# A four-layer graph network on one core: counting only tile ends in setup, another order in layer 3's attention loop, and layer 1's row sums on VectorE

## The chip, the cores and the metric

The kernel runs on one core of one Trainium2 chip. The metric is the device time of one execution in microseconds (us), the median over three executions. The engines are TensorE (PE; its weight loads are shown as PEld and overlap its matmuls), VectorE (DVE), ScalarE (ACT), GpSimd (POOL), and SyncE (SP), which here issues most transfers. Each engine works through its own list of instructions in order, and they wait for each other on semaphores.

## What is computed

A graph of N = 12,500 nodes and E = 200,000 edges, the edges sorted by their destination. A node's feature row has 160 numbers: 64 scalars and 32 vectors of three components. Layers 0 and 2 are graph convolutions, layers 1 and 3 are attention layers over each node's incoming edges. For an edge from `src` to `dst`, layer 3 computes, cut to what matters:

```
ms = src_s[edge_src] + dst_s[edge_dst]; mv = src_v[edge_src] + dst_v[edge_dst]
h  = silu(ln(edge_scalars @ rw1 + rb1)); h = silu(ln(h @ rw2 + rb2)); w = h @ rw3 + roff
ds = [w1*ms, w4*(mv . Y1)/sqrt3]
dv = [(w2*ms) Y1, w3*mv, w5*(mv x Y1)/sqrt2]
ls, lv = ds @ lin_ws + lin_bs, dv @ lin_wv          # alpha (8 heads x 8), value scalars, value vectors
a  = sum_k smooth_leaky(alpha) * alpha_dot          # one logit for each head
a  = softmax of a over the edges with the same dst
out[dst] = sum of value * a; then a projection, a second norm and a feed-forward part
```

Layer 1 has the same shape with four heads, a gate, and a second tensor product ahead of its values. After each edge phase a node phase reads the sums of each node, projects them, adds them to the node's row, and writes the tables that the next edge phase gathers from.

## The kernel before

**Sizes.** Edges are padded to T = 1,568 tiles of 128; nodes to NT = 98 tiles of 128. An edge loop handles G = 4 tiles a round, S = 392 rounds. The phases run one after the other: `setup`, `node_phase` 0, `edge_conv` 0, a small `carry_phase`, `node_phase` 1, `edge_attention` 1, and so on to `node_phase` 4.

**How the order is written.** Each engine has a hand-written list of stages with lags, passed to `rounds()` (L72). In turn i of an engine's loop, each stage of the list is done for round i minus its lag. `wait(engine, steps, r, name)` waits until another engine (or the same one) has done the named step of round r. So an engine's order inside a turn is the order of its list, and everything behind a waiting instruction waits too.

**Setup.** SP issues nine loads. DVE waits for all of them, splits every edge's destination into `hi` (its node tile) and `lo` (its place in that tile) over 128x1568 numbers (L244 and the two after it), makes `chain` (L250) and the penalties `pen` that mark where a run of equal destinations ends, which SP stores to DRAM. Then follow 392 rounds of `hots` (L258 to L270): two one-hot matrices for four edge tiles, which PE multiplies and accumulates in `count` (L310), so that `counts[lo, hi]` is the number of edges of each node. Their prefix sums give for each node the row of its last edge, `e.last`, and the row of its carry from an earlier tile, `e.carry`, which node phases 1 to 4 use as gather indices. At the end one row `-BIG` is stored behind the penalties (L223), and every store is waited for.

**Node phase 0** makes layer 0's tables: per tile of nodes DVE takes mean and variance, POOL takes a power for the inverse root (L1952) and one small product (L1954), ACT normalises, PE turns the tile with the identity (L2062, L2063) and multiplies (L2072, L2074), ACT copies (L2179 to L2191), DVE updates the node rows (L2381, L2383).

**The attention loop of layers 1 and 3.** `fetch` (POOL, L1067) issues eight indirect gathers a round, one for each tile of the source and of the destination table, into `row`. `add_rows` adds the two into `m`: in layer 1 on POOL (L1086), in layer 3 on DVE (L1523). ACT's `wrap` copies 64 columns of `m` behind its end for the cross product. DVE's `product_a` makes the products of vectors (L1533 to L1538), `product_b` scales them with the radial weights `w` and combines them into `x1`, `x2`, `x3` (L1551 to L1565). The stages of layer 3, with their lags:

- PE: `weights` (lag 4, L1171), `ex` (lag 6, L1203), `turn` (lag 5, L1127: turns x1, x2, x3), `maps_al` (lag 5, L1242: alpha), `zt` (lag 1, L1158), `maps_at` (lag 5, L1262: the logits), `z` (lag 0, L1142), `maps_sv` (lag 5, L1229, L1234, L1235: values), `sums` (lag 6, L1223: sums over equal destinations)
- ACT: `exps` (L1333), `wrap`, `spread`, `turn` (L1314: copies what PE turned), `bends` (L1387), `silu` (L1303, L1307), `squares` (L1291), `joint`, `same_dst`
- DVE: `scaled`, `product_a` (lag 4), `joint` (lag 6, L1585 to L1591: values times weights of attention), `bends` (lag 5, L1596: smooth leaky ReLU on alpha), `product_b` (lag 4), `hidden` (L1515), `variance` (L1493, L1495), `add_rows` (lag 3, L1523), `shifts` (lag 5, L1641: logits against the run's maximum)
- POOL: `fetch` (lag 3), `power` (L1091)

In this list `product_b` waits for the radial weights, and it writes single buffers, which `turn` of the round before must have read:

```
if not L1:
    wait(dve, PW, r, "w")
if not early(r, 1):
    wait(dve, PX, r - 1, "x3")
```

`maps_at` waits for DVE's `bends`, `bends` for ACT's, `sums` and DVE's `shifts` come behind. In layer 1 PE's and DVE's orders are longer, and are left as they are by the change, but for `add_rows`. The functions that the change touches, as they stand before it:

Of the kernel before, what the change touches and what calls it, by code (L numbers as in the profile page):

```python
# [23 lines left out]
BF16 = mybir.dt.bfloat16  # L24
# [5 lines left out]
P = 128  # L30
# [4 lines left out]
G = 4  # L35
# [87 lines left out]
def setup(nc, ctx, d):  # L123
# [34 lines left out]
    with ExitStack() as loc:  # L158
# [9 lines left out]
        RW = EP // P  # L168
        iota = tmp("iota", [P, P])
        hi_i = tmp("hi_i", [P, T], I32)  # L170
        hi = tmp("hi", [P, T])
        lo = tmp("lo", [P, T])
        is_lo = tmp("is_lo", [P, 2, G, P], BF16)
        is_hi = tmp("is_hi", [P, 2, G, NT], BF16)
# [7 lines left out]
        end = tmp("end", [P, NT])  # L182
        beg = tmp("beg", [P, NT])
        has = tmp("has", [P, NT])
        w0 = tmp("w0", [P, NT])
        w1 = tmp("w1", [P, NT])
        til = tmp("til", [P, NT])
        til_i = tmp("til_i", [P, NT], I32)
# [4 lines left out]
        loaded, stored = sem("loaded"), sem("stored")  # L193
# [6 lines left out]
        def _(sp):  # L200
            load_blocks(sp, loaded, [
# [20 lines left out]
            sp.wait_ge(ready, 3)  # L222
            sp.dma_start(e.pens[EP:EP + P].rearrange("(a f) -> a f", a=1), tri[0:1, :]).then_inc(stored, 16)  # L223
# [15 lines left out]

        @block.vector  # L240
        def _(dve):
            dve.wait_ge(loaded, 9 * 16)
            dve.wait_ge(consts, 6)
            nc.vector.tensor_scalar(hi_i[:, :], e.dst[:, :], 7, None, ALU.logical_shift_right).then_inc(vec, 1)  # L244
# [15 lines left out]
            def hots(r, b, n):  # L260
                if not early(r):
                    dve.wait_ge(counted, r - 1)
                nc.vector.tensor_tensor(is_lo[:, b], iota[:, :].unsqueeze(1).to_broadcast([P, G, P]),
                                        lo[:, bass.ds(r * G, G)].unsqueeze(2).to_broadcast([P, G, P]),
                                        ALU.is_equal).then_inc(hot, 1)
                nc.vector.tensor_tensor(is_hi[:, b], iota[:, 0:NT].unsqueeze(1).to_broadcast([P, G, NT]),
                                        hi[:, bass.ds(r * G, G)].unsqueeze(2).to_broadcast([P, G, NT]),
                                        ALU.is_equal).then_inc(hot, 1)
# [8 lines left out]

# [8 lines left out]
            nc.vector.tensor_scalar(w0[:, :], end[:, :], float(-1 - ZERO_ROW), None, ALU.add).then_inc(vec, 1)
            dve.wait_ge(vec, 13)
            nc.vector.tensor_tensor(w0[:, :], w0[:, :], has[:, :], ALU.mult).then_inc(vec, 1)
            dve.wait_ge(vec, 14)
            nc.vector.tensor_scalar(e.last[:, :], w0[:, :], float(ZERO_ROW), None, ALU.add).then_inc(vec, 1)  # L290
            dve.wait_ge(vec, 15)

            nc.vector.tensor_scalar(til_i[:, :], e.last[:, :], 7, None, ALU.logical_shift_right).then_inc(vec, 1)
            dve.wait_ge(vec, 16)
            nc.vector.tensor_copy(til[:, :], til_i[:, :]).then_inc(vec, 1)
            dve.wait_ge(vec, 17)

            nc.vector.scalar_tensor_tensor(out=w1[:, :], in0=til[:, :], scalar=float(P), in1=beg[:, :],
                                           op0=ALU.mult, op1=ALU.is_gt).then_inc(vec, 1)
            dve.wait_ge(vec, 18)  # L300
            nc.vector.tensor_tensor(w1[:, :], w1[:, :], has[:, :], ALU.mult).then_inc(vec, 1)
            dve.wait_ge(vec, 19)
            nc.vector.scalar_tensor_tensor(out=w0[:, :], in0=til[:, :], scalar=float(-ZERO_CARRY), in1=w1[:, :],
                                           op0=ALU.add, op1=ALU.mult).then_inc(vec, 1)
            dve.wait_ge(vec, 20)
            nc.vector.tensor_scalar(e.carry[:, :], w0[:, :], float(ZERO_CARRY), None, ALU.add).then_inc(vec, 1)
            dve.wait_ge(vec, 21)
            nc.vector.memset(tri[0:1, :], -BIG).then_inc(ready, 1)

        @block.tensor  # L310
        def _(pe):
            def count(r, b, n):
                pe.wait_ge(hot, 2 * r + 2)
                for g in range(G):
                    first = isinstance(r, int) and r == 0 and g == 0
                    final = isinstance(r, int) and r == S - 1 and g == G - 1
                    mm = nc.tensor.matmul(counts[:, 0:NT], is_lo[:, b, g], is_hi[:, b, g],
                                          start=first, stop=final)
                mm.then_inc(counted, 1)
# [500 lines left out]
def edge_attention(nc, e, d, layer):  # L820
# [19 lines left out]
    with ExitStack() as loc:  # L840
# [223 lines left out]
        def _(pool):  # L1064
# [15 lines left out]
            def add_rows(r, b, n):  # L1080

                pool.wait_ge(rows_in[b], 32 * G * (n + 1))
                if not early(r):
                    wait(pool, VP, r - 2, "vs")
                pool.nop(nofuse=True)
                nc.gpsimd.tensor_tensor(m[:, b, :, 0:W], row[:, b, 0], row[:, b, 1], ALU.add).then_inc(KM.sem, 1)  # L1086

# [9 lines left out]
            stages = [(fetch, LP - 2), (add_rows, LP - 1)] if L1 else [(fetch, LP - 2), (power, 0)]  # L1097
# [6 lines left out]
        def _(pe):  # L1104
# [160 lines left out]
            def maps2(r, b, n):  # L1265
                wait(pe, AZ, r, "x3")
                if not early(r, 1):
# [7 lines left out]
                   [(weights, LW), (ex, LE), (turn, LT), (maps_al, LT), (zt, 1), (maps_at, LT),  # L1275
                    (z, 0), (maps_sv, LT), (sums, LJ)], S, extra=((zt, z), 2) if not L1 else ((), 0))

        @block.scalar
        def _(act):
# [120 lines left out]
            def halves(r, b, n):  # L1400
                if not early(r, 1):
# [7 lines left out]
                   [(exps, LE), (wrap, LP), (spread, LJ), (turn, LT), (bends, LT), (silu, 1), (squares, 0),  # L1409
                    (joint, LJ), (same_dst, LJ - 1)], S, extra=((silu, squares), 2) if not L1 else ((), 0))  # L1410

        @block.vector
        def _(dve):
# [213 lines left out]
            def shifts(r, b, n):  # L1627
# [8 lines left out]
                if not early(r):  # L1636
# [29 lines left out]
def node_phase(nc, e, d, layer):  # L1666
# [20 lines left out]
    with ExitStack() as loc:  # L1687
# [32 lines left out]
        if ffn:  # L1720
# [23 lines left out]
            ps_g = ps("ps_g", [P, 512])  # L1744
        if opens:
# [185 lines left out]
        def _(pool):  # L1931
# [54 lines left out]
        def _(pe):  # L1986
# [89 lines left out]
            def warm(r, p, k):  # L2076

                for _ in range(4 if p == 0 else 1):
# [6 lines left out]
                   ([(warm, 0)] if join and inner else []), NT, RB)  # L2085

# [127 lines left out]
        def _(dve):  # L2214
# [157 lines left out]
            def store_tables(r, p, k):  # L2372
# [17 lines left out]
                else:  # L2390
# [81 lines left out]
```

## Time and profile before

| | us |
|---|---|
| median of three executions | 18921.55 |
| least and greatest of them | 18896.64 to 18934.07 |
| the profiled execution, its own time | 18927.58 |
| its span (first to last instruction) | 18925.9 |
| PE busy in the span | 15308.6 (81%) |
| DVE busy | 15149.4 (80%) |
| POOL busy | 12776.9 (68%) |
| ACT busy | 10265.7 (54%) |

Times within the span count from its start. Setup runs from 0 to 483.20, node phase 0 from there to 690, layer 1's edge loop from 3441 to 8882, layer 2's from 9536 to 11830, layer 3's from 12442 to 18240. Busy time is an average over stages with different limits; a change in one stage is to be read from that stage. The clock given for a stretch is the one that the throttle granted to TensorE: 1.00 is 2.4 GHz, 0.50 is 1.2 GHz, and anything between is a mean over time at these two.

### The profile page before, as it was taken

How to read it: one execution, taken by the hardware profiler on the slowest of the kernel's cores; microseconds unless marked ns; L12 is line 12 of the kernel's file. 1: busy time of each engine (PE TensorE's matmuls, PEld its weight loads, DVE VectorE, ACT ScalarE, POOL GpSimd, SP SyncE). 2: the span in 40 equal slices, each digit the busy share in tenths (PEclk: the TensorE clock that was granted, in tenths of full speed). 3: DMA queues.
4: the chain of work that ended last, by engine and by line, in shares of the span. 5: the costliest groups of instructions: out<-in, count | busy, mean ns of one | idle time of the engine just before them, and what ended most of it. 6: DMA issues, size and time to landing. Idle time of an engine off the chain costs nothing. (4 is left out here: it accounts for less than half of the span.)

```text
span 18925.9 us, 407357 instructions
## 1 busy us (share of the span) xinstructions
PE 15308.6 (81%) x94843; PEld 12310.7 (65%) x94843; DVE 15149.4 (80%) x37017; ACT 10265.7 (54%) x26963; POOL 12776.9 (68%) x11958
## 2 busy tenths in 40 slices
PE   4899987899999999998655655768888888888867
PEld 2555555688888888887455555456766676667655
DVE  9688874799999999998677777477777777777767
ACT  0444444566776676665355555445555555555545
POOL 0577766777777777775577777556666667666645
PEclk9899998999999999999577777889999989999988
DMA  0599983433333333333378888333333333333323
GB/s 36 149 264 262 263 242 104 91 98 98 98 98 97 98 98 98 97 98 78 70 217 239 240 242 238 87 91 100 97 100 100 99 97 101 100 100 98 100 73 61
DMA packets 2142800, 2421.92 MB, mean 128 GB/s; under 512 B 311506, under 2 KB 1680567, under 8 KB 2142199
## 3 DMA queue, kind: packets, MB, share of 16 engines
q1 hardware_dynamic: 1622006, 1379.54, 23.7%
q0 software_dynamic: 520576, 1040.31, 23.1%
q14 instruction: 182, 1.48, 0.0%
q8 instruction: 36, 0.59, 0.0%
HBM read 1623.88 MB, written 794.75 MB: 128 GB/s over the span
## 5 line engine op out<-in xcount | busy, mean ns | idle before, releaser
L644 POOL DMA_INDIRECT edge_row<-table_src,setup_src_cols x3136 | 3424.8, 1092 | 955.5 <-issue 857.7
L1076 POOL DMA_INDIRECT edge_row<-table_src,setup_src_cols x3136 | 3175.1, 1012 | 1180.0 <-issue 868.1
L1076 POOL DMA_INDIRECT edge_row<-table_dst,setup_dst_cols x3136 | 3198.2, 1020 | 955.6 <-issue 955.0
L691 PE MATMUL edge_ps_a<-edge_msg,edge_same 128*128 128x384 f32 (+1 forms) x6272 | 1978.3, 445 | 1076.4 <-DVE edge_msg L814 758.0
L691 PEld LDWEIGHTS edge_ps_a<-edge_msg,edge_same 128*128 128x128 f32 x6272 | 1191.9, 222 | 1718.3 <-issue 1012.9
L720 ACT COPY edge_out<-edge_ps_a 128x384 f32<-128x384 f32 (+1 forms) x2352 | 1050.2, 462 | 930.9 <-PE edge_ps_a L691 924.9
L1091 POOL TENSOR_TENSOR edge_rs<-edge_ve,setup_minus_half 128x8 f32<-128x8 f32 (+1 forms) x394 | 897.5, 2278 | 956.9 <-DVE edge_ve L1495 956.6
L1366 ACT COPY edge_out<-edge_ring 128x328 f32<-128x328 f32 (+1 forms) x1568 | 677.7, 432 | 1518.8 <-PE edge_ring L1223 1444.3
L1234 PE MATMUL edge_ps_v<-edge_w_v,edge_x2t 128*128 128x64 f32 x6272 | 1318.4, 295 | 23.1 <-DVE edge_msg L1591 10.0
L1235 PE MATMUL edge_ps_v<-edge_w_v,edge_x3t 128*128 128x64 f32 x6272 | 1318.2, 295 | 0.0
L1223 PE MATMUL edge_ring<-edge_msg,edge_same 128*128 128x164 f32 (+1 forms) x6272 | 1279.5, 342 | 26.7 <-DVE edge_msg L1591 5.7
L1127 PE MATMUL edge_ring<-setup_ident,edge_x 128*128 128x128 f32 x6272 | 968.2, 277 | 313.6 <-ACT edge_x1t L1314 313.5
L1223 PEld LDWEIGHTS edge_ring<-edge_msg,edge_same 128*128 128x128 f32 x6272 | 1018.9, 209 | 138.1 <-ACT edge_z3t L1314 117.9
L1234 PEld LDWEIGHTS edge_ps_v<-edge_w_v,edge_x2t 128*128 128x128 f32 x6272 | 1054.3, 211 | 46.3 <-DVE edge_msg L1591 37.3
L1235 PEld LDWEIGHTS edge_ps_v<-edge_w_v,edge_x3t 128*128 128x128 f32 x6272 | 1055.2, 211 | 0.0
L1127 PEld LDWEIGHTS edge_ring<-setup_ident,edge_x 128*128 128x128 f32 x6272 | 699.1, 142 | 477.3 <-issue 477.3
L1536 DVE TENSOR_TENSOR edge_t<-edge_m,setup_ea_cols 128x384 f32<-128x384 f32 x784 | 440.2, 562 | 686.2 <-ACT edge_m L1319 686.2
L797 DVE TENSOR_TENSOR edge_u<-edge_row,setup_ea_cols 128x1024 f32<-128x1024 f32 x392 | 480.9, 1227 | 546.1 <-DMA edge_row<-table_src,setup_src_cols 527.5
L1086 POOL TENSOR_TENSOR edge_m<-edge_row 128x640 f32<-128x640 f32 x392 | 740.9, 1890 | 231.0 <-issue 211.1
L711 ACT ACTIVATE edge_sig<-edge_ps_w 128x640 f32<-128x640 f32 x392 | 275.6, 703 | 1044.4 <-PE edge_ps_w L676 841.3
L1242 PE MATMUL edge_ps_l<-edge_x1t,edge_w_al 128*128 128x512 f32 (+1 forms) x1568 | 834.2, 614 | 5.3 <-DVE edge_arg L1641 4.4
L676 PE MATMUL edge_ps_w<-edge_w_rad,edge_feat 128*128 128x160 f32 x3136 | 712.5, 390 | 13.4 <-DMA edge_feat<-in_ea_rows 13.4
(402 smaller groups left out, 45922.8 us busy)
## 6 DMA issues: line engine op xcount, KB each, us to landing
edge_dst_b<-in_dst_rows SPq DMA_DIRECT2D x1568, 256.0 KB, 4.9
edge_rows<-edge_out SPq DMA_DIRECT2D x784, 384.0 KB
edge_rows<-edge_out SPq DMA_DIRECT2D x392, 352.0 KB
edge_rows<-edge_out SPq DMA_DIRECT2D x392, 336.0 KB, 4.2
edge_rows<-edge_out SPq DMA_DIRECT2D x392, 320.0 KB, 3.9
edge_row<-table_src,setup_src_cols POOLq DMA_INDIRECT x6272, 4.8
edge_feat<-in_ea_rows SPq DMA_DIRECT2D x392, 130.0 KB
edge_pen<-resets SPq DMA_DIRECT2D x3136, 16.1 KB
```

What stands on the lines that cost most here:

```text
L644: pool.indirect_dma_start(row[:, p, g, :], None, e.tsrc[layer], bass.IndirectOffsetOnAxis(ap=e.src[:, t:t + 1], axis=0))\
L676: mm = nc.tensor.matmul(ps_w[:, b, g, 0:(192 if L0 else W)], lhs, w_b[:, :] if L0 else w_a[:, :], start=True, stop=True)
L691: mm = nc.tensor.matmul(ps_a[:, bank, 0:MW], same[:, b, g], msg[:, b, g], start=True, stop=True)
L720: nc.scalar.copy(out[:, b, per * u:per * u + per], ps_a[:, at[0]:at[-1] + 1, 0:MW])\
L1076: pool.indirect_dma_start(row[:, b, k, g, :], None, table, bass.IndirectOffsetOnAxis(ap=cols[:, t:t + 1], axis=0))\
L1086: nc.gpsimd.tensor_tensor(m[:, b, :, 0:W], row[:, b, 0], row[:, b, 1], ALU.add).then_inc(KM.sem, 1)
L1091: nc.gpsimd.tensor_tensor(rs[:, k0:k1, :].rearrange("p k g -> p (k g)"), ve[:, k0:k1, :].rearrange("p k g -> p (k g)"), e.mhalf[:, 0:G * ( ...
L1127: t = tp(ring[i][:, g * P:(g + 1) * P], a2[:, g, P * (k - 1):P * k], e.ident[:, :])
L1223: t = mm(bank[:, 256 * g:256 * g + MW], same[:, b, 2 * k + g], msg[:, b, 2 * k + g], start=True, stop=True)
L1234: mm(ps_v[:, g, 0:64], xt[:, g * P:(g + 1) * P], wv[:, 0, :], start=True, stop=True)
L1235: t = mm(ps_v[:, g, 64:128], yt[:, g * P:(g + 1) * P], wv[:, 1, :], start=True, stop=True)
L1242: mm(ps_l[0:P if L1 else C0, :], w_al[:, :], x1t[:, :], start=True, stop=True).then_inc(PM.sem, 1)
```

## The change

It has three parts.

1. **Setup.** The 392 rounds of one-hots over all edges go. Of each edge tile only the last edge's destination is looked at: 1,568 numbers, loaded as 112 x 14 by one more transfer of SP, ahead of the nine. DVE makes two one-hots of them, PE multiplies 14 times. Their prefix sums give, for each node n, the number of edge tiles that end at a destination up to n, that is the tile in which the node's last edge lies. **Node phase 0** then gets for each tile of nodes one indirect gather by POOL (`fetch_tile`: the tile of destinations of each node), and two DVE operations (`count_upto`) that count those up to the node. Behind its loop two matmuls and 14 dependent small DVE operations on 128x98 numbers give `e.last` and `e.carry`.
2. **Layer 1.** `add_rows` leaves POOL and is the first stage of DVE's list. The wait for `product_b` of two rounds before goes to ACT's `wrap` as well.
3. **Layer 3.** On PE, `z` comes ahead of `maps_at`. On ACT, `wrap` moves to lag LP - 1 behind `same_dst`, ahead of `joint`. On DVE, `add_rows` moves up behind `scaled`, and `product_b` ahead of `joint` and `bends`.

The diff, cut to its core:

```diff
@@ setup
+            sp.dma_start(tile_end[:, :], d["dst_cols"][P - 1:P, :].rearrange("a (p f) -> (a p) f", p=TP)).then_inc(ends_in, 16)
...
-            rounds(dve, [(hots, 0)], S)
-            dve.wait_ge(counted, S)
+            tt(is_lo[:, :, :], iota[0:TP, :].unsqueeze(1).to_broadcast([TP, TQ, P]),
+               lo[:, :].unsqueeze(2).to_broadcast([TP, TQ, P]), ALU.is_equal).then_inc(hot, 1)
+            tt(is_hi[:, :, :], iota[0:TP, 0:NT].unsqueeze(1).to_broadcast([TP, TQ, NT]),
+               hi[:, :].unsqueeze(2).to_broadcast([TP, TQ, NT]), ALU.is_equal).then_inc(hot, 1)
+            dve.wait_ge(loaded, 9 * 16)
...
+            dve.wait_ge(counted, 1)
...
-            rounds(pe, [(count, 1)], S)
+            pe.wait_ge(hot, 2)
+            for q in range(TQ):
+                mm = nc.tensor.matmul(counts[:, 0:NT], is_lo[:, q], is_hi[:, q], start=q == 0, stop=q == TQ - 1)
@@ edge_attention, POOL
-            def add_rows(r, b, n):
...
-            stages = [(fetch, LP - 2), (add_rows, LP - 1)] if L1 else [(fetch, LP - 2), (power, 0)]
+            stages = [(fetch, LP - 2)] + ([] if L1 else [(power, 0)])
@@ edge_attention, PE, layer 3
-                   [(weights, LW), (ex, LE), (turn, LT), (maps_al, LT), (zt, 1), (maps_at, LT),
-                    (z, 0), (maps_sv, LT), (sums, LJ)], S, extra=((zt, z), 2) if not L1 else ((), 0))
+                   [(weights, LW), (ex, LE), (turn, LT), (maps_al, LT), (zt, 1), (z, 0),
+                    (maps_at, LT), (maps_sv, LT), (sums, LJ)], S, extra=((zt, z), 2) if not L1 else ((), 0))
@@ edge_attention, ACT
                 wait(act, KM, r, "m")
+                if not early(r):
+                    wait(act, VP, r - 2, "vs")
...
-                   [(exps, LE), (wrap, LP), (spread, LJ), (turn, LT), (bends, LT), (silu, 1), (squares, 0),
-                    (joint, LJ), (same_dst, LJ - 1)], S, extra=((silu, squares), 2) if not L1 else ((), 0))
+                   [(exps, LE), (spread, LJ), (turn, LT), (bends, LT), (silu, 1), (squares, 0),
+                    (same_dst, LJ - 1), (wrap, LP - 1), (joint, LJ)], S, extra=((silu, squares), 2) if not L1 else ((), 0))
@@ edge_attention, DVE
-            rounds(dve, [(joint, LJ), (product_a, LP), (product_b, LP), (second, LT), (shifts, LT)]
+            rounds(dve, [(add_rows, LP - 1), (joint, LJ), (product_a, LP), (product_b, LP), (second, LT), (shifts, LT)]
                    if L1 else
-                   [(scaled, 1), (product_a, LP), (joint, LJ), (bends, LT), (product_b, LP),
-                    (hidden, 1), (variance, 0), (add_rows, LP - 1), (shifts, LT)], S,
+                   [(scaled, 1), (add_rows, LP - 1), (product_a, LP), (product_b, LP), (joint, LJ), (bends, LT),
+                    (hidden, 1), (variance, 0), (shifts, LT)], S,
@@ node_phase, layer 0 only
+            def fetch_tile(r):
+                p, k = r % RB, r // RB
+                if k:
+                    wait(pool, NC_, r - RB, "upto")
+                    pool.wait_ge(rows_in[p], 16 * k)
+                pool.indirect_dma_start(trow[:, p, :], None, d["dst_rows"].rearrange("a (t f) -> (a t) f", f=P),
+                                        bass.IndirectOffsetOnAxis(ap=e.carry[:, r:r + 1], axis=0)).then_inc(rows_in[p], 16)
...
+            def count_upto(r, p, k):
+                dve.wait_ge(rows_in[p], 16 * (k + 1))
+                done(tt(upto[:, b, :], trow[:, p, :], node_id[:, bass.ds(r, 1)].to_broadcast([P, P]), ALU.is_le))
+                wait(dve, NC_, r, "upto")
+                done(nc.vector.tensor_reduce(both[:, 1, bass.ds(r, 1)], upto[:, b, :], AX.X, ALU.add))
...
+                mm(ps_b, up[:, :], both[:, :, :], start=True, stop=False)
+                mm(ps_b[:, :, 1:NT], corner[:, :], both[:, :, 0:NT - 1], start=False, stop=True).then_inc(turned, 1)
...
+                link(nc.vector.tensor_copy(both[:, 0, :], e.carry[:, :]))
+                link(nc.vector.tensor_copy(prv[:, :, :], ps_p[:, 0:2 * NT].rearrange("p (a n) -> p a n", a=2)))
...
+                link(ts(e.carry[:, :], w0[:, :], float(ZERO_CARRY), None, ALU.add))
```

## Rows read from the trace of the kernel before

**Rows 1.** Busy time by stage: stretch, length, PE, PEld, DVE, ACT, POOL, clock, DMA share, GB/s
```profile
483.20:690.00 206.80, 157.84 (x578) 112.98 (x578) 106.80 (x487) 122.07 (x483) 80.50 (x199) 0.73 0.12 38
3441.00:8882.00 5441.00, 5092.66 (x39000) 4410.33 (x39000) 5101.77 (x11709) 3796.49 (x10136) 3996.36 (x3501) 1.00 0.37 97
9536.00:11830.00 2294.00, 1359.44 (x6252) 1246.63 (x6251) 1744.87 (x3128) 1235.10 (x3133) 1814.24 (x1561) 0.75 0.83 240
12442.00:18240.00 5798.00, 4824.52 (x32777) 4046.86 (x32776) 4525.95 (x9767) 3083.53 (x7414) 3964.20 (x3508) 0.92 0.37 99
```

**Rows 2.** Timeline of setup: start, length, engine, line, operation, idle before
```profile
42.90 0.98 DVE L244 TENSOR_SCALAR setup_hi_i<-setup_dst_cols 128x1568 int32<-128x1568 int32 x1 [42.90 <-DMA setup_node_attr<-in_attr]
...
46.63 1.78 DVE L250 TENSOR_TENSOR setup_chain<-setup_ends 128x1568 f32<-128x1568 int32 x1
...
55.94 0.55 SPq L219 DMA_DIRECT2D carry_rows<-setup_crow  x2
...
480.84 0.23 SPq L223 DMA_DIRECT2D resets<-setup_tri  x1
```

**Rows 3.** Timeline of a tile of node phase 0
```profile
602.69 0.35 DVE L2381 SCALAR_TENSOR_TENSOR setup_x_nodes<-node_ps_o,setup_node_attr,setup_x_nodes 128x128 f32 x1 [0.93 <-ACT node_tab L2191]
```

**Rows 4.** Timeline of layer 1: VectorE and POOL at one moment
```profile
6012.89 1.96 DVE L1560 TENSOR_TENSOR edge_dot<-edge_dot 128x128 f32<-128x128 f32 x1
...
6013.13 1.56 POOL L1086 TENSOR_TENSOR edge_m<-edge_row 128x640 f32<-128x640 f32 x1
```

**Rows 5.** Timeline of PE in layer 1, one round apart
```profile
5005.19 0.28 PE L1203 MATMUL edge_ps_s<-setup_ident,edge_arg 128*128 128x128 f32 x1
...
5018.90 0.28 PE L1203 MATMUL edge_ps_s<-setup_ident,edge_arg 128*128 128x128 f32 x1
```

**Rows 6.** Timeline of a round of layer 3 at full clock
```profile
14902.37 0.41 DVE L1551 TENSOR_TENSOR edge_x<-edge_m,edge_ps_w 128x256 f32<-128x256 f32 x1
...
14904.17 0.28 DVE L1560 TENSOR_TENSOR edge_dot<-edge_dot 128x128 f32<-128x128 f32 x1
...
14904.78 1.06 PE L1229 MATMUL edge_ps_s<-edge_w_s,edge_x1t 128*128 128x64 f32 x8
...
14904.90 0.95 POOL L1076 DMA_INDIRECT edge_row<-table_dst,setup_dst_cols  x1 [0.31 <-issue]
...
14905.03 0.67 DVE L1515 SCALAR_TENSOR_TENSOR edge_h1t<-edge_th,edge_ring 64x512 f32<-64x512 f32 x1
...
14907.37 0.82 DVE L1523 TENSOR_TENSOR edge_m<-edge_row 128x640 f32<-128x640 f32 x1
...
14907.46 1.36 PE L1223 MATMUL edge_ring<-edge_msg,edge_same 128*128 128x168 f32 x8
...
14908.66 1.68 PE L1171 MATMUL edge_ps_w<-edge_w_rad,edge_h2t 128*128 128x224 f32 x8
...
14911.47 0.30 PE L1203 MATMUL edge_ps_s<-setup_ident,edge_arg 128*128 128x128 f32 x1 [1.14 <-ACT edge_arg L1333]
...
14912.72 0.42 DVE L1585 TENSOR_TENSOR edge_msg<-edge_ps_s,edge_msg 128x256 f32<-128x256 f32 x1
...
14913.08 0.63 PE L1127 MATMUL edge_ring<-setup_ident,edge_x 128*128 128x128 f32 x4 [0.33 <-ACT edge_x1t L1314]
...
14915.51 0.68 DVE L1596 SCALAR_TENSOR_TENSOR edge_bend<-edge_bend,edge_ps_l 64x512 f32<-64x512 f32 x1 [0.73 <-ACT edge_bend L1387]
...
14916.33 0.43 PE L1262 MATMUL edge_ps_l<-edge_bend,edge_w_ad 128*32 128x128 f32 x8 [1.03 <-DVE edge_bend L1596]
```

**Rows 7.** Busy time inside a longer round of layer 3, columns of Rows 1
```profile
15008.40:15015.30 6.90, 6.90 (x32) 6.90 (x32) 5.49 (x12) 1.04 (x2) 3.84 (x3) 0.51 0.06 14
```

**Rows 8.** Timeline of PE in that round
```profile
15008.31 1.76 PE L1229 MATMUL edge_ps_s<-edge_w_s,edge_x1t 128*128 128x64 f32 x8
...
15013.27 2.36 PE L1223 MATMUL edge_ring<-edge_msg,edge_same 128*128 128x168 f32 x8
```

**Rows 9.** Waits in layer 3: us in total, times, longest
```profile
PE edge_ps_l L1262 <- DVE edge_bend L1596: 400.6, 391, 1.6
```

More of the change, by code:

```diff
@@ L168, in setup @@
         RW = EP // P
+        TP, TQ = 112, T // 112
         iota = tmp("iota", [P, P])
[L170 to L174, printed above, removed]
+        tile_end = tmp("tile_end", [TP, TQ], I32)
+        hi_i = tmp("hi_i", [TP, TQ], I32)
+        hi = tmp("hi", [TP, TQ])
+        lo = tmp("lo", [TP, TQ])
+        is_lo = tmp("is_lo", [TP, TQ, P], BF16)
+        is_hi = tmp("is_hi", [TP, TQ, NT], BF16)
         ends = tmp("ends", [P, T + 1], I32)
@@ L177, in setup @@
         pen = tmp("pen", [P, RW])
+        pad = tmp("pad_resets", [1, P])
         tri = tmp("tri", [P, P])
@@ L181, in setup @@
         offs = tmp("offs", [P, NT + 1])
[L182 to L188, printed above, removed]
+        tile_of = tmp("tile_of", [P, NT])
         zrow = tmp("zrow", [P, 3 * P])
@@ L221, in _ @@
                     n += 1
-            sp.wait_ge(ready, 3)
-            sp.dma_start(e.pens[EP:EP + P].rearrange("(a f) -> a f", a=1), tri[0:1, :]).then_inc(stored, 16)
+            sp.dma_start(e.pens[EP:EP + P].rearrange("(a f) -> a f", a=1), pad[:, :]).then_inc(stored, 16)
             sp.wait_ge(stored, 16 * n)
@@ L247, in _ @@
             dve.wait_ge(vec, 2)
-            nc.vector.scalar_tensor_tensor(out=lo[:, :], in0=hi[:, :], scalar=-float(P), in1=e.dst[:, :],
+            nc.vector.scalar_tensor_tensor(out=lo[:, :], in0=hi[:, :], scalar=-float(P), in1=tile_end[:, :],
                                            op0=ALU.mult, op1=ALU.add).then_inc(vec, 1)
-            nc.vector.tensor_tensor(e.chain[:, :], ends[:, 1:T + 1], ends[:, 0:T], ALU.is_equal).then_inc(vec, 1)
-            nc.vector.tensor_tensor(pen[:, :], run[:, 1:RW + 1], run[:, 0:RW], ALU.is_equal).then_inc(vec, 1)
+            dve.wait_ge(vec, 3)
@@ new lines, in _ @@
+            tt(is_lo[:, :, :], iota[0:TP, :].unsqueeze(1).to_broadcast([TP, TQ, P]),
[3 more added lines that the diff above has]
+            dve.wait_ge(loaded, 9 * 16)
+            tt(e.chain[:, :], ends[:, 1:T + 1], ends[:, 0:T], ALU.is_equal).then_inc(vec, 1)
@@ L253, in _ @@
+            tt(pen[:, :], run[:, 1:RW + 1], run[:, 0:RW], ALU.is_equal).then_inc(vec, 1)
             dve.wait_ge(vec, 5)
-            nc.vector.tensor_scalar(pen[:, :], pen[:, :], 2 * BIG, -BIG, ALU.mult, ALU.add).then_inc(ready, 1)
+            ts(pen[:, :], pen[:, :], 2 * BIG, -BIG, ALU.mult, ALU.add).then_inc(ready, 1)
             nc.vector.memset(crow[:, 0:W + 8], 0.0).then_inc(crowed, 1)
             nc.vector.memset(crow[:, W + 8:W + 16], -BIG).then_inc(crowed, 1)
-            dve.wait_ge(crowed, 2)
+            nc.vector.memset(pad[:, :], -BIG).then_inc(crowed, 1)
@@ L258, in _ @@
+            dve.wait_ge(crowed, 3)
             nc.vector.memset(zrow[:, :], 0.0).then_inc(ready, 1)
[L260 to L268, printed above, removed]
@@ L280, in _ @@
             dve.wait_ge(vec, 9)
-            nc.vector.tensor_tensor(end[:, :], sums[:, P:P + NT], offs[:, 0:NT], ALU.add).then_inc(vec, 1)
-            nc.vector.tensor_scalar(has[:, :], cnt[:, :], 0.0, None, ALU.is_gt).then_inc(vec, 1)
+            tt(tile_of[:, :], sums[:, P:P + NT], offs[:, 0:NT], ALU.add).then_inc(vec, 1)
+            dve.wait_ge(vec, 10)
+            ts(tile_of[:, :], tile_of[:, :], float(T - 1), None, ALU.min).then_inc(vec, 1)
             dve.wait_ge(vec, 11)
-            nc.vector.tensor_tensor(beg[:, :], end[:, :], cnt[:, :], ALU.subtract).then_inc(vec, 1)
@@ L286, in _ @@
[L286 to L308, printed above, removed]
+            nc.vector.tensor_copy(e.carry[:, :], tile_of[:, :]).then_inc(vec, 1)
@@ L310, in _ @@
         @block.tensor
         def _(pe):
[L312 to L319, printed above, removed]
@@ L1078, in fetch @@
                             .then_inc(rows_in[b], 16)
-            def add_rows(r, b, n):
[L1082 to L1086, printed above, removed]
             def power(q, b, n):
@@ L1744, in node_phase @@
             ps_g = ps("ps_g", [P, 512])
+        if layer == 0:
+            trow = tmp("tile_row", [P, RB, P], I32)
+            upto = tmp("upto", [P, 2, P])
+            both = tmp("tile_and_count", [P, 2, NT])
+            prv = tmp("previous", [P, 2, NT])
+            node_id = tmp("node_id", [P, NT])
+            up = tmp("up", [P, P])
+            corner = tmp("corner", [P, P])
+            end, beg, has, w0, w1, til = (tmp(n, [P, NT]) for n in ("end", "beg", "has", "w0", "w1", "til"))
+            til_i = tmp("til_i", [P, NT], I32)
+            ps_p = ps("ps_previous", [P, 512])
+            rows_in = [e.pool_dma_sem(tag + f"tile_row_in{b}") for b in range(RB)]
+            masks = sem("masks")
+            NC_ = Steps(sem("vec_counts"), ["upto", "cnt"])
+            turned, fin = sem("pe_previous"), sem("vec_last_rows")
         if opens:
@@ L2085, in _ @@
                    ([(warm, 0)] if join and inner else []), NT, RB)
+            if layer == 0:
+                pe.wait_ge(masks, 5)
+                pe.wait_ge(fin, 1)
+                wait(pe, NC_, NT - 1, "cnt")
+                ps_b = ps_p[:, 0:2 * NT].rearrange("p (a n) -> p a n", a=2)
+                mm(ps_b, up[:, :], both[:, :, :], start=True, stop=False)
+                mm(ps_b[:, :, 1:NT], corner[:, :], both[:, :, 0:NT - 1], start=False, stop=True).then_inc(turned, 1)
         @block.scalar
@@ L2236, in counted @@
                 return done
+            def count_upto(r, p, k):
+                b, n = pair(r, p, k)
+                done = counted(NC_)
+                dve.wait_ge(rows_in[p], 16 * (k + 1))
+                if early(r, 1):
+                    dve.wait_ge(masks, 5)
+                if not early(r):
+                    wait(dve, NC_, r - 2, "cnt")
+                done(tt(upto[:, b, :], trow[:, p, :], node_id[:, bass.ds(r, 1)].to_broadcast([P, P]), ALU.is_le))
+                wait(dve, NC_, r, "upto")
+                dve.nop(nofuse=True)
+                done(nc.vector.tensor_reduce(both[:, 1, bass.ds(r, 1)], upto[:, b, :], AX.X, ALU.add))
             def factors(r, p, k):
```

40 lines of the change are left out of this document (36 added, 4 removed).

## The prediction

> **What bounds the kernel now.** I read the profile by stages, since each engine's share over the whole span mixes stages with different limits. First the table of busy time by stage [rows 1]: the two attention loops take 5441 and 5798 us of the 18926, so 391 rounds take 13.92 us each in layer 1 and 14.83 in layer 3. In layer 1 PE is busy 94% of the time at a granted clock of 1.00, in layer 3 83% at 0.92. That is what the reader is to see first: layer 3 spends part of its time at 1.2 GHz, layer 1 none. The two stages with less busy PEs, node phase 0 (76%) and layer 2 (59%), show 0.73 and 0.75. Second, the timeline of setup [rows 2], which is one serial chain on DVE. Third, a round of layer 3 at full clock, instruction by instruction [rows 6], then a longer round [rows 7, 8] and the waits of PE [rows 9].
>
> **The profiled execution** took 18927.6; the median is 6 less. I sum against 18927.6 and take 6 off at the end. About 0.2% (38 us) is what a measurement of this kernel can tell from no change.
>
> **Setup.** Before, DVE starts at 42.90, when the last load has landed, works 3.73 us to L250 at 46.63, and SP's last of the early stores is issued at 55.94 for 0.55, until 56.49; the next issue is at 480.84 [rows 2]. In between lie only the counting rounds and their prefix sums. They go, and the pad row that was stored last is ready early. The three operations ahead of L250 and the new one-hots are done while the loads still run: the tile ends come with the first transfer. Saved: 480.84 - 56.49 + 3.73 = 428.1. Added: one more issue ahead of the nine loads (0.28, half of the two at 55.94) and one memset (0.28, as L1560 [rows 6]). The prefix sums now run beside the stores. **-427.5.** If the one-hots weren't hidden by the loads they'd cost some us; the bounds are -420 and -428.
>
> **Node phase 0.** A tile takes 206.8/98 = 2.11 us. POOL is busy 80.5/98 = 0.82 of it, DVE 1.09 [rows 1]; DVE waits 0.93 ahead of L2381 [rows 3]. POOL gets one indirect gather per tile, 0.95 us and 0.31 of issue (L1076 [rows 6]): 0.82 + 1.26 = 2.08, which with POOL's waits between its two small operations passes the present round. I take 2.3: (2.30 - 2.11) x 98 = +19. DVE's two operations of 128 columns (0.28 each) fit into its idle 0.93. The 14 chained operations at the end at 0.3 to 0.4 and two matmuls are on the path: +6. **+25**; bounds 0 (gather in the gaps) and +60 (the power for the inverse root waits behind half a gather in every tile).
>
> **Layer 1.** POOL's 128x640 sum and DVE get in each other's way: L1560 takes 1.96 us while L1086 runs beside it for 1.56 [rows 4], against 0.28 undisturbed [rows 6]. DVE is busy 5101.8/391 = 13.05 a round. The sum on DVE costs 0.82 (layer 3's L1523 [rows 6]), and the disturbance, at most 1.68 and by my estimate half of that, goes: 13.05 + 0.82 - 0.8 = 13.1. PE can't go faster than its own work, and two of its L1203 lie 13.71 apart in a round without a long wait [rows 5]. So PE stays the bound: (13.71 - 13.92) x 392 = **-82**. The lower bound is -90. The upper one is the case that DVE's add isn't covered, 0.82 x 392 = +321 (a rival below). No wait of another engine is lengthened: the gathers of the next round but one need `m`'s sum done, and DVE does it first in its turn.
>
> **Layer 3, at full clock.** Before, the loop that closes on itself goes through PE, ACT and DVE, and PE waits in two places: 1.14 ahead of `ex` (L1203) and 1.03 ahead of `maps_at` (L1262), besides 0.33 ahead of the last `turn` (L1127) [rows 6]. After, `product_b` stands ahead of `joint` and `bends`, and it must wait for `turn` of the round before, which PE does in the same turn. So one new chain closes: from `ex` to the end of `turn`, 14911.47 to 14913.71, 2.24; `product_b`, 14902.37 to 14905.03, 2.66; `joint`, 14912.72 to 14914.78 (0.73 ahead of L1596), 2.06; `bends` to `maps_at`, 14915.51 to 14916.33, 0.82; `maps_at` 0.43; `maps_sv` to `sums`, 14904.78 to 14907.46, 2.68; `sums` to `weights` 1.20; `weights` 1.68, then `ex` again [rows 6]. Sum 13.77. A group of matmuls shown at 1.36 is followed after 1.20 (L1223), so some 0.1 to 0.2 comes off twice: 13.5 to 13.8, I take **13.65**. `same_dst` on ACT, which `ex` used to wait behind, now has time. DVE's and POOL's own work stays below it: 4525.95/391 = 11.6, and 3964.2/391 = 10.1 with eight issues of 0.31, 12.6 [rows 1, 6]. Behind the waiting `product_b` on DVE stand `joint`, `bends` and `shifts`, and PE's `maps_at` waits for them.
>
> **Layer 3, the clock.** PE's waits don't go; they are put together. Its work in a full-clock round is about 13.74 - 1.14 - 1.03 - 0.33 = 11.2, so 2.4 us remain to wait in the new one: 0.33 at `turn` and some **2.1 in one piece** ahead of `maps_at`, since `z` now comes before it and nothing stands between. Now its wait there is 1.03 on average and never over 1.6 [rows 9]. The longer rounds of layer 3 begin their half-speed stretch about where `maps_sv` starts: in 15008.40 to 15015.30 PE is busy all the time at clock 0.51 [rows 7]. `maps_sv` and `sums` start 15013.27 - 15008.31 = 4.96 apart there, against 2.68 [rows 8, 6]; `sums` is 2.36 against 1.36, 1.00 more. So a fall costs 2.28 + 1.00 = 3.28 us a round, as these groups lie on the chain. The mean of 14.83 against 13.74 says that (14.83 - 13.74)/3.28 = one round in three, at this price, has one now. The new wait comes just ahead of the same place and is twice as long, and the stages with less busy PEs have the lower clocks [rows 1]. I forecast a fall in nine rounds of ten: 13.65 + 0.9 x 3.28 = 16.6, (16.6 - 14.83) x 392 = **+694**. Bounds: falls in no round, -463; in every one with 13.8, +882.
>
> The trace shows falls in a loop in which no such wait is over 1.6 us. The Trainium skill, in "TensorE: Matmul & The Clock Gate", section "HAM oscillation — how this bites in real kernels", holds that it is long idle gaps between bursts that bring the clock down; by that rule alone a wait of 2.1 wouldn't, every round would take 13.65, and layer 3 would give -463 in place of +694. The trace disagrees, since the clock is 0.92 there with no such gap; the same page's section "A second HAM failure mode: psum-queue depth-cycling" has a kernel whose clock falls through frequent short idles, and with that the trace agrees.
>
> **Sum:** -427.5 + 25 - 82 + 694 = +209.5; 18927.6 + 209.5 - 6 = **19131**.
>
> **The rivals.**
> *A, the forecast (0.50):* a fall in nearly every round. Its own range: falls in three of four rounds at 13.65 (16.11, +502) to every round at 13.8 (+882), with the small parts' bounds 18,935 to 19,370.
> *B (0.17), falls as often as now:* for it speaks that the sum of PE's waits doesn't grow (2.4 against 2.5), so its busy share stays. One in three: 13.65 + 0.33 x 3.28 = 14.73, -39; one in four: 14.47, -141. I take one in four: 18,296.
> *C (0.13), the other side: no fall at all.* The wait ahead of `ex` is gone, and from `maps_at` over `sums`, `weights`, `ex` and `turn` PE works in one stretch of 0.43 + 2.68 + 1.20 + 1.68 + 2.24 = 8.2 us. If it is the two waits close to each other, not one long one, that bring the clock down, 13.65 holds in all rounds: -463, 17,974. This decides as soon as the falls become rarer than (14.83 + 484.5/392 - 13.65)/3.28 = 0.74 of the rounds: below that share the kernel is faster. Against it stand layer 2 and node phase 0.
> *D (0.15), falls in each round but short:* the full clock comes back after half of what it costs now, 1.6 a round: 15.25, +165, 18,602.
> *E (0.05), A with DVE as the bound of layer 1:* +321 in place of -82, 19,530. Against it stands the 0.6 us between 13.1 and 13.71.
> That setup or layer 1 don't do what they say isn't a case: the rounds are out of the program.
>
> **How the numbers follow.** The time is A's. The range from 18,270 to 19,400 takes in A, B and D and leaves out C and E, 0.18. Faster by over 0.2% are B, C and D: 0.45; within it the low edge of A and what lies between D and A: 0.05; slower, A and E: 0.50.
>
> **What would show it.** Setup's span 427 shorter; node phase 0 some 225 to 235 long. Layer 1's L1560 at 0.28 throughout, rounds of 13.7. In layer 3: PE's wait ahead of L1203 gone, that ahead of L1262 at about 2.1, DVE's ahead of L1551 put down to PE's L1127; a granted clock of 0.7 to 0.8 and rounds of 16 to 17. If the clock stays at 0.92 or more, the step from the longer wait to the fall is wrong, and the time with it; if the wait ahead of L1262 is 1 us or the rounds at full clock are not 13.5 to 13.8, the new chain is wrong.

## The result and the profile after

The changed kernel takes 19271.47 us (median of 3, 19252.06 to 19276.87) against 18921.55: it is **slower** by 1.85%, ratio 1.0185, 95% interval 1.0162 to 1.0208, which is clear of no change. The forecast was 19131 with a range to 19400. The profiled execution has a span of 19269.7, 343.8 more than before. Line numbers of the new kernel differ: before's L1203, L1262, L1551, L1596, L1560 are L1157, L1216, L1507, L1552, L1516 here.

Where the time went, from the starts of the first and the last instruction of a kind in each stage (PE's table matmuls for node phase 0, `edge_ps_a` matmuls for the convolutions, `arg` for the attention loops):

| | before | after | difference |
|---|---|---|---|
| first table matmul of node phase 0 | 496.5 | 68.9 | -427.6 (setup) |
| node phase 0, first to last table matmul | 196.7 | 238.7 | +42.0 |
| from there to the first sum of layer 0 | 20.3 | 26.1 | +5.8 |
| layer 0's edge loop | 2084.5 | 2072.0 | -12.5 |
| layer 1's edge loop | 5440.9 | 5384.0 | -56.9 |
| layer 2's edge loop | 2295.8 | 2292.1 | -3.7 |
| layer 3's edge loop | 5792.6 | 6592.4 | +799.8 |

That makes +346.9, and -3.1 lies in the rest. The -12.5 of layer 0 is in an untouched stage and was not followed up; the four kernels of the experiments show 2065 to 2082 for it. Everything hangs on layer 3: 391 rounds of 16.86 us instead of 14.81.

First the stages again, with the columns of [rows 1]:

```profile
57.00:330.00 273.00, 189.91 (x606) 144.38 (x607) 171.85 (x712) 136.05 (x493) 195.50 (x307) 0.96 0.21 61
3064.00:8448.00 5384.00, 5054.23 (x39069) 4397.73 (x39070) 5104.43 (x12105) 3806.96 (x10153) 3140.54 (x3101) 1.00 0.37 98
9085.00:11380.00 2295.00, 1353.30 (x6255) 1240.91 (x6256) 1748.30 (x3135) 1233.59 (x3128) 1807.56 (x1560) 0.76 0.83 240
12000.00:18590.00 6590.00, 5570.42 (x32738) 4906.70 (x32737) 4429.25 (x9746) 3085.76 (x7413) 3756.02 (x3494) 0.80 0.33 87
```

Against [rows 1]: layer 3's clock went from 0.92 to 0.80, layer 1's and layer 2's stayed (1.00; 0.76 against 0.75). PE's busy time in layer 3 grew from 4825 to 5570 us for the same instructions, since they ran longer at half speed. VectorE's hardly moved.

The 0.96 of the first row must not be read as a faster node phase 0. The trace has no record of the clock before 306.6 us, and the row counts what is missing as 1.00 (in the kernel before it is missing until 505.2, so that [rows 1]'s 0.73 is somewhat too high). The table matmuls of node phase 0 tell more, before and after (count | busy us, mean ns):

```profile
L2072 PE MATMUL node_ps_o<-node_w_open,node_h_t 128*128 128x256 f32 x196 | 92.3, 567 | 0.9 <-DVE setup_x_nodes L2383 0.9
```

```profile
L2065 PE MATMUL node_ps_o<-node_w_open,node_h_t 128*128 128x256 f32 x196 | 103.6, 632 | 0.5 <-ACT node_tab L2190 0.5
```

Before, such a matmul takes 0.62 to 0.73 us where the clock is recorded at 0.50, and 0.38 to 0.46 where it is at 1.00. After, 194 of the 196 take 0.63. So PE runs node phase 0 at half speed nearly throughout. The phase isn't longer by that, as POOL sets its pace (below).

Setup, its end (against [rows 2]): VectorE goes on at 43.03, and the pad row is stored at 53.01 instead of 480.84.

```profile
43.03 1.79 DVE L253 TENSOR_TENSOR setup_chain<-setup_ends 128x1568 f32<-128x1568 int32 x1 [36.38 <-DMA setup_node_attr<-in_attr]
...
53.01 0.25 SPq L220 DMA_DIRECT2D resets<-setup_pad_resets  x1
```

Node phase 0, POOL's part of one tile:

```profile
202.10 0.58 POOL L1923 TENSOR_TENSOR node_rs<-node_mv,setup_minus_half 128x1 f32<-128x1 f32 x1
...
202.78 0.27 POOL L1925 TENSOR_SCALAR node_nb<-node_mv,node_rs 128x1 f32<-128x1 f32 x1
...
203.52 1.03 POOL L1959 DMA_INDIRECT node_tile_row<-in_dst_rows,setup_carry_row  x1 [0.47 <-issue]
...
204.59 0.72 POOL L1923 TENSOR_TENSOR node_rs<-node_mv,setup_minus_half 128x1 f32<-128x1 f32 x1
```

Read the starts: the power at 202.10, the product at 202.78, the gather at 203.52 after 0.47 of issue, the next power at 204.59 as soon as the gather's 1.03 are over. POOL never waits for another engine here, and a tile takes 238.7/97 = 2.46 us.

Layer 1, groups by form over its edge loop, first before, then after (count | busy us, mean ns):

```profile
L1560 DVE TENSOR_TENSOR edge_dot<-edge_dot 128x128 f32<-128x128 f32 x390 | 376.6, 966 | 0.0
```

```profile
L1516 DVE TENSOR_TENSOR edge_dot<-edge_dot 128x128 f32<-128x128 f32 x390 | 109.4, 280 | 0.0
```

The disturbance that [rows 4] showed once is gone: the mean falls from 0.97 to 0.28 us. Before, 165 of 392 took 1.9 us in the mean and up to 2.17, and the others 0.28; now none takes over 0.29. PE still waits 170 and 138 us behind ScalarE's copies (157 and 138 before), the 14 us that it waited for VectorE are gone, and nothing else is above 1 us; it is still the bound.

Layer 3, PE's waits (us in total, times, longest), then one round:

```profile
PE edge_ps_l L1216 <- DVE edge_bend L1552: 862.3, 391, 4.6
PE edge_ring L1081 <- ACT edge_x1t L1268: 158.1, 391, 0.5
PE edge_ps_s L1157 <- ACT edge_arg L1289: 0.8, 1, 0.8
```

```profile
14803.86 2.55 PE L1177 MATMUL edge_ring<-edge_msg,edge_same 128*128 128x168 f32 x8
...
14806.20 1.79 PE L1125 MATMUL edge_ps_w<-edge_w_rad,edge_h2t 128*128 128x224 f32 x8
...
14807.83 0.27 PE L1157 MATMUL edge_ps_s<-setup_ident,edge_arg 128*128 128x128 f32 x1
...
14809.57 0.63 PE L1081 MATMUL edge_ring<-setup_ident,edge_x 128*128 128x128 f32 x4 [0.48 <-ACT edge_x1t L1268]
...
14810.24 0.42 DVE L1507 TENSOR_TENSOR edge_x<-edge_m,edge_ps_w 128x256 f32<-128x256 f32 x1 [4.70 <-PE edge_ring L1081]
...
14812.95 0.41 DVE L1541 TENSOR_TENSOR edge_msg<-edge_ps_s,edge_msg 128x256 f32<-128x256 f32 x1
...
14814.92 0.67 DVE L1552 SCALAR_TENSOR_TENSOR edge_bend<-edge_bend,edge_ps_l 64x512 f32<-64x512 f32 x1
...
14815.74 0.43 PE L1216 MATMUL edge_ps_l<-edge_bend,edge_w_ad 128*32 128x128 f32 x8 [2.22 <-DVE edge_bend L1552]
...
14816.10 1.48 PE L1183 MATMUL edge_ps_s<-edge_w_s,edge_x1t 128*128 128x64 f32 x8
```

The wait ahead of L1157 is gone (415 us before, now 0.8), the one ahead of the logits' matmuls L1216 is 862.3/391 = 2.21 us instead of 400.6/391 = 1.02 [rows 9]. `product_b` (L1507) starts when PE's `turn` has ended, after VectorE was idle for 4.70. Then the chain runs as forecast (times from 14800): `product_b` takes 2.71, until 12.95, `joint` 1.97, until 14.92, and `bends` to `maps_at` 0.82, until 15.74. `sums` is shown at 2.55 instead of 1.36 [rows 6]: it runs at half speed.

### The profile page after: what moved, and what is told of

Read it like the earlier page. It is cut to its first block and busy times, and to the rows that moved or that the text cites. A ratio compares the mean times of both kernels' runs of the same rounds, so it can differ in the third digit from the quotient of the medians.

```text
span 19269.7 us, 403371 instructions
## 1 busy us (share of the span) xinstructions
PE 15838.1 (82%) x93293; PEld 13069.8 (68%) x93293; DVE 14694.7 (76%) x36828; ACT 10288.5 (53%) x26963; POOL 11824.4 (61%) x11669
## 5 line engine op out<-in xcount | busy, mean ns | idle before, releaser
L1045 POOL TENSOR_TENSOR edge_rs<-edge_ve,setup_minus_half 128x8 f32<-128x8 f32 (+1 forms) x394 | 652.8, 1657 | 1946.3 <-DVE edge_ve L1451 1946.2
L1177 PE MATMUL edge_ring<-edge_msg,edge_same 128*128 128x164 f32 (+1 forms) x6272 | 1622.4, 411 | 26.0 <-DVE edge_msg L1547 5.7
L1507 DVE TENSOR_TENSOR edge_x<-edge_m,edge_ps_w 128x256 f32<-128x256 f32 x392 | 165.0, 421 | 1817.0 <-PE edge_ring L1081 1811.2
L1189 PE MATMUL edge_ps_v<-edge_w_v,edge_x3t 128*128 128x64 f32 x6272 | 1530.6, 335 | 0.0
L1188 PE MATMUL edge_ps_v<-edge_w_v,edge_x2t 128*128 128x64 f32 x6272 | 1486.5, 327 | 0.1
L1177 PEld LDWEIGHTS edge_ring<-edge_msg,edge_same 128*128 128x128 f32 x6272 | 1323.7, 262 | 138.2 <-ACT edge_z3t L1268 117.2
L1189 PEld LDWEIGHTS edge_ps_v<-edge_w_v,edge_x3t 128*128 128x128 f32 x6272 | 1257.1, 248 | 0.0
L1188 PEld LDWEIGHTS edge_ps_v<-edge_w_v,edge_x2t 128*128 128x128 f32 x6272 | 1222.5, 242 | 0.2 <-DVE edge_msg L1547 0.2
L1216 PE MATMUL edge_ps_l<-edge_bend,edge_w_ad 128*32 128x128 f32 x6272 | 339.1, 287 | 863.9 <-DVE edge_bend L1552 863.9
L1125 PE MATMUL edge_ps_w<-edge_w_rad,edge_h2t 128*128 128x224 f32 x3136 | 964.2, 471 | 3.1 <-DVE edge_h2t L1471 3.1
L1125 PEld LDWEIGHTS edge_ps_w<-edge_w_rad,edge_h2t 128*128 128x128 f32 x3136 | 870.7, 285 | 56.2 <-DVE edge_h2t L1471 3.3
```

Source lines behind the costliest of these rows:

```text
L1045: nc.gpsimd.tensor_tensor(rs[:, k0:k1, :].rearrange("p k g -> p (k g)"), ve[:, k0:k1, :].rearrange("p k g -> p (k g)"), e.mhalf[:, 0:G * ( ...
L1125: t = mm(ps_w[:, g, 0:224], lhs, w_rad[:, :], start=True, stop=True)
L1177: t = mm(bank[:, 256 * g:256 * g + MW], same[:, b, 2 * k + g], msg[:, b, 2 * k + g], start=True, stop=True)
L1188: mm(ps_v[:, g, 0:64], xt[:, g * P:(g + 1) * P], wv[:, 0, :], start=True, stop=True)
L1189: t = mm(ps_v[:, g, 64:128], yt[:, g * P:(g + 1) * P], wv[:, 1, :], start=True, stop=True)
```

## The experiments

All start from the changed kernel, and change layer 3 alone. Their ratios are to the kernel before, whose median beside them was 18901.22.

### The orders of layer 3 put back

```diff
-                   [... (zt, 1), (z, 0), (maps_at, LT), (maps_sv, LT), (sums, LJ)]
+                   [... (zt, 1), (maps_at, LT), (z, 0), (maps_sv, LT), (sums, LJ)]
```

and ScalarE's and VectorE's lists of layer 3 as they were before.

> The changed kernel with the three orders of layer 3 (PE, ScalarE, VectorE) put back as they were before. Theory (the rounds of layer 3 grew from 14.8 to 16.9 us and all of the loss lies there): 392 x (14.8 - 16.9) = -810, so 19271 - 810 = 18,460 us, clock in layer 3 back at 0.92. Rival (the loss comes from elsewhere, such as the other parts of the change disturbing layer 3): 19,000 or more.

Measured: 18521.19 us, ratio 0.9799 (0.9773 to 0.9825), clock 0.92 in layer 3, 14.91 us a round. Setup, node phase 0 and layer 1 together bring 2%, and the three orders of layer 3 cost 19271 - 18521 = 750 us. The theory holds; of the 61 us over its figure 392 x 0.1 = 39 lie in layer 3, where 126 rounds are over 15 us against 115 in the kernel before, and the rest is within the spread between executions (18471 to 18567).

### PE's order alone put back

The diff above and nothing else.

> The changed kernel with only PE's order of layer 3 put back (the logits' matmuls ahead of z again). Theory (PE's one long wait ahead of the logits brings the clock down; z used to hide part of it only in the new order): z comes on the chain, rounds at full clock 13.6 + 1.9 = 15.5, the wait ahead of the logits is 4 us, the clock falls in every round: 18.0 to 18.8 us a round, 19,700 to 20,050 us in all. Rival (the falls come from z standing ahead of the wait): rounds of 15.5 without a fall, 18,730.

Measured: 20685.33 us, ratio 1.0946 (1.0928 to 1.0965), 20.44 us a round. Busy time over layer 3, and PE's longest wait:

```profile
12000.00:19990.00 7990.00, 6296.13 (x32735) 5615.06 (x32734) 4432.63 (x9744) 3099.28 (x7413) 3795.16 (x3493) 0.73 0.27 72
```

```profile
PE edge_ps_l L1216 <- DVE edge_bend L1552: 1534.4, 390, 4.6
```

The wait of 4 us came as expected, the time is well above what was expected. The clock tells how: at 0.73, (1 - 0.73)/0.5 = 54% of a round, 11.0 us, is at half speed. If work done at half speed takes twice as long, this costs 5.5 us, not 3.3, and 20.4 - 5.5 = 14.9 would be the round without it. That is an estimate: no run shows this order at full clock. The expectation, with 15.5 for that round, had taken the price of a fall as a constant. The rival, no fall at all, is out. And beside VectorE's new order, PE's new order is a gain: it takes the round from 20.44 to 16.86.

### VectorE's order alone put back

```diff
-                   [(scaled, 1), (add_rows, LP - 1), (product_a, LP), (product_b, LP), (joint, LJ), (bends, LT),
-                    (hidden, 1), (variance, 0), (shifts, LT)]
+                   [(scaled, 1), (product_a, LP), (joint, LJ), (bends, LT), (product_b, LP),
+                    (hidden, 1), (variance, 0), (add_rows, LP - 1), (shifts, LT)]
```

> The changed kernel with only VectorE's order of layer 3 put back (product_b behind joint and bends, add_rows late); PE and ScalarE as changed. Theory (the chain through product_b makes the long wait): z now covers the wait ahead of the logits, 1.0 us less of waiting, so PE waits 1.1 at ex and hardly at the logits, rounds of 13.7 or less, with falls in no more than a third: 13.5 to 14.8 us a round, 17,950 to 18,460 us. Rival (PE's order alone does the harm): 16.5 and more a round, 19,100 or more.

Measured: 17527.79 us, ratio 0.9274 (0.9258 to 0.9289): **faster than both kernels**, and by more than any theory gave it. Rounds of 12.36 us, not one of 391 over 15. Layer 3's busy time, and PE's waits:

```profile
12000.00:16830.00 4830.00, 4345.15 (x32706) 3636.07 (x32706) 4468.84 (x9745) 3071.28 (x7412) 3848.17 (x3493) 1.00 0.44 119
```

```profile
PE edge_ps_s L1157 <- ACT edge_arg L1289: 316.3, 388, 1.1
PE edge_ring L1081 <- ACT edge_x1t L1268: 157.4, 389, 0.5
PE edge_ps_l L1216 <- DVE edge_bend L1552: 3.8, 3, 1.6
```

The clock is 1.00. The wait ahead of the logits is gone, for `z` fills it, and `product_b` stands behind `bends`, so that no work of the logits waits for it. What is left is 0.8 ahead of `ex`. VectorE is busy 4468.8 of 4830 us, 93%, the highest share of any engine; by the trace it is the bound now. The expected 13.5 had kept a wait of 1.1 at `ex`; the chain before (ex, turn, `bends`, logits, `z`, values) loses `z`'s two matmul groups, which are about 2 us long at full clock, when `z` runs inside the wait. That account is read from the order and was not tried by itself. So VectorE's new order is what hurts: beside PE's and ScalarE's new lists it takes the round from 12.36 to 16.86.

### Nine matmuls in the wait

```diff
+            def fill(r, b, n):
+                for _ in range(9):
+                    mm(ps_l[C0:P, P:2 * P], e.ident[:, 0:C0], e.ident[:, :], start=True, stop=True)
...
-                   [... (zt, 1), (z, 0), (maps_at, LT), (maps_sv, LT), (sums, LJ)]
+                   [... (zt, 1), (z, 0), (fill, LT), (maps_at, LT), (maps_sv, LT), (sums, LJ)]
```

> The changed kernel, and between z and the logits' matmuls of layer 3 PE does nine matmuls more of 128 columns (0.2 us each at full clock, 1.9 us in all) whose result nobody reads, in a corner of a bank that is not used. Theory (the wait of 2.2 us in one piece brings the clock down, at 3.3 us a round): the wait shrinks to 0.3, the clock stays at 1.00, rounds of 13.6: 19271 - 392 x 3.3 = 17,980 us. Rival (the clock falls for another reason, or the round is long for another reason and the clock follows): the filler is added to rounds that stay at 16.9 or grow to 18, 19,270 to 19,700.

Measured: 18013.24 us (18010.64 to 18016.59), ratio 0.953 (0.9514 to 0.9546), 33 us from the theory's 17,980. Layer 3's busy time and PE's waits:

```profile
12020.00:17330.00 5310.00, 5111.21 (x39722) 4442.88 (x39723) 4429.25 (x9742) 3083.68 (x7407) 3873.11 (x3491) 1.00 0.39 108
```

```profile
PE edge_ring L1081 <- ACT edge_x1t L1272: 158.0, 390, 0.5
PE edge_ps_l L1216 <- DVE edge_bend L1556: 8.5, 5, 3.5
```

This is the decisive run. PE has more to do than in the changed kernel, every order is the same, and the time is 1258 us less. The clock is 1.00, the rounds 13.60 us on average, one of 391 over 15. The chain through `product_b` is left as it was, and it still sets the pace: `maps_at` starts 0.82 us behind the start of `bends`, as in the changed kernel. So 13.60 is its length at full clock, and 16.86 - 13.60 = 3.26 us a round is the clock's part. Rival D (a short fall) and the rival of this run (the clock only follows a round that is long for another reason) are out. What the run doesn't tell is whether it is the length of the one wait or PE's idle time in all that counts, for the matmuls take away both.

**Not tried:** layer 1's sums back on POOL, node phase 0 without its gathers, `product_b` alone or `add_rows` alone moved on VectorE, PE's order alone new without ScalarE's, a filler of half the size, and a run with the same sum of waits divided in another way and every order kept. What is said on those parts below is read from the trace.

## Why the prediction was right, and where its sizes were off

**Setup.** Forecast -427.5, measured -427.6. The one-hots were done by 6.7 us, while the loads ran to 43.03, so nothing of them was left on the path.

**Node phase 0.** Forecast +25, measured 42.0 + 5.8 = +48, with 238.7 us from the first to the last table matmul where the sign to look for was 225 to 235. The end (+6) was right. The step that was mis-sized is POOL's: I named it as the bound and took 2.3 us a tile, and it is 2.46. The row of layer 3 gave 0.95 and 0.31 for a gather, here, in place of [rows 6], it is 1.03 and 0.47; with 0.58, a gap of 0.10 and 0.27 that is 2.45. The busy total of [rows 1] had hidden the gaps between POOL's small operations. That it is POOL, and not VectorE's two counts, is read from the starts alone.

**Layer 1.** Forecast -82, measured -56.9: rounds of 13.77 instead of 13.71. PE is the bound, the sum on VectorE is covered, and L1516 is at 0.28, as said. The step that was mis-sized is the round read from [rows 5]. From one L1203 to the next the kernel before takes 13.72 in its shortest rounds and 13.79 to 14.5 in the others, and 13.71 is one of the shortest. After, from one L1157 to the next, nearly every round takes 13.78: the long ones are gone, and the shortest didn't stay. The disturbance costs L1560 0.69 us a round, where half of 1.68 was my estimate. The part is not isolated by a run, but all four kernels of the experiments repeat the 13.77.

**Layer 3 at full clock.** Forecast 13.65 along the chain through `product_b`, measured 13.60 where the clock is held.

**Layer 3, the wait.** Forecast 2.1 in one piece, 0.33 at `turn`, none at `ex`; measured 2.21, 0.40 and none.

**Layer 3, the clock.** Forecast a price of 3.28 a fall, measured 3.26. The 13.74 that the price and the present share of falls start from is one round at full clock, 14907.0 to 14920.74; the mean of before's rounds up to 15 us is 13.84. Forecast falls in nine of ten rounds, measured 390 of 391 over 15 us. This share is the term that was too small: 0.1 x 3.28 x 392 = 129 us, of which the 0.05 of the round at full clock take 20 back: +799.8 instead of +694. With node phase 0's 23 and layer 1's 25, and 19 that the untouched stages gave, that is the distance between 19131 and 19271, but for 6 us. The step from a wait of 2.1 to a fall was a judgement from the stages' busy shares, with no row of such a wait and a chance of 0.50; it came true, and the loss was 350 us where 209 were forecast. The 18,935 and 19,370 given as A's own range don't follow from its terms, which make 18,906 and 19,362.

**Rival B (falls as often as now)** rested on the sum of PE's waits not growing. It didn't grow: (415.4 + 400.6 + 155.7)/391 = 2.5 us a round before, where the 415.4 are those ahead of L1203 and the 155.7 those ahead of `turn`, and (862.3 + 158.1)/391 = 2.6 after. Yet rounds over 15 us went from 115 to 390. So their sum alone doesn't tell how often the clock falls; how they are divided and where they stand is what differs most, but the orders differ as well, and no run holds these apart. **Rival C** (no fall, 17,974) is what happens with the filler in, at 18,013; as a forecast for this change it was wrong. The Trainium skill's page "TensorE: Matmul & The Clock Gate", section "HAM oscillation — how this bites in real kernels", has the clock fall through long idle gaps between bursts; this case's trace doesn't bear out that only they count, since the clock was 0.80 with a wait of 2.2 us a round. The same page of the Trainium skill, in its section "A second HAM failure mode: psum-queue depth-cycling", tells of a clock that falls through frequent short idles; with that the trace agrees. **Rival E** had no part: VectorE is busy 95% of layer 1 and PE doesn't wait for it.

What the prediction did not look for is that two of its reorderings pull in opposite directions. PE's and ScalarE's new lists, beside VectorE's old one, take the round from 14.91 (13.84 in the rounds up to 15 us) to 12.36; VectorE's new list more than gives it back. PE's list by itself brings 3.58 us beside VectorE's new one (20.44 to 16.86); what it brings beside the old one, and what ScalarE's list does, was not tried. Nor was whether `product_b` or `add_rows` brings the loss; the chain read above speaks for `product_b`. I summed one chain for the whole new order and so found its length, but not that the order had a far better half.

## What to carry to other kernels

Where a loop's engine waits in one piece ahead of its densest matmuls, cost the round at both clocks before moving work: here two waits put together cost more than they saved, though their sum stayed the same. Put independent work of the same engine into the wait, such as the next round's; if there is none, a few matmuls that nobody reads can pay for themselves, as they did here. Where a row gives a clock, look whether the trace has records for that stretch, and compare the length of one matmul. And when a change moves the lists of several engines, sum the chain for each move alone as well as for all.

## What the runs showed of the hardware

The price of a fall need not be constant. It was 3.3 us in the kernel before (its rounds over 15 us take 17.15 in the mean, the others 13.84) and 3.26 in the changed one. With PE's order put back more of each round is at half speed. As an estimate, half the time at half speed is lost, and the rounds split as follows (clock by the granted clock of layer 3's loop):

| kernel | round, us | clock | at half speed, us | without it |
|---|---|---|---|---|
| before | 14.81 | 0.92 | 2.4 | 13.6 |
| changed | 16.86 | 0.80 | 6.7 | 13.5 |
| PE's order put back | 20.44 | 0.73 | 11.0 | 14.9 |
| nine matmuls more | 13.60 | 1.00 | 0 | 13.6 |
| VectorE's order put back | 12.36 | 1.00 | 0 | 12.4 |

The fourth column is (1 - clock)/0.5 times the second, and the last takes half of it off. Where the full-clock round is measured, the estimate takes 0.1 to 0.2 us too much off: 13.84 was measured before, and 13.60 for the changed kernel's chain. The 14.9 has no such measurement beside it. In the changed kernel and with PE's order put back the wait ahead of the logits is 2.2 and 3.9 us; with the filler and with VectorE's order put back it is nil, and PE's longest wait is 0.8 us on average, ahead of `ex` with VectorE's order put back. Between the kernel before, with waits of 1.0 and 1.1 apiece and three rounds in ten over 15 us, and the changed one, with 2.2 in one piece and nearly all, no run lies.
